# Second spline products in two halves and two PSUM banks, with the rows weighted and scattered by halves

## The edit

The second spline products of a tile go in two halves. Blocks 0 and 1 are summed together along the 16 basis functions into `pv[:, 1, 0:256]`; then, after all 16 sigmoids are done, blocks 2 and 3 (where the tile has them) into another bank, `ring[:, 1, 0, 0:256]`, which `hidden_transposed` also writes and the sigmoids read. Each half has a bias row and a semaphore of its own (`k_low`, `k_mm[1]`), and a 1-column product of zeros carries the second one. VectorE weights the halves one after the other, GpSimd scatters the first half at `k_ylow` and the second at `k_y`. `hidden_transposed(k)` now also waits until the second half of tile k-1 has been weighted.

```diff
@@ -331,6 +331,7 @@
         m_x = [sem(f"m_x_{u}") for u in range(MROWS)]
         k_grec, k_srec, m_grec, m_srec = ([sem(f"{name}_{u}") for u in range(RECS)] for name in (
             "k_grec", "k_srec", "m_grec", "m_srec"))
+        k_low, k_ylow = sem("k_low"), sem("k_ylow")
         k_xT, k_hT, k_st2, k_st, k_cf, k_zn, k_y, k_add, k_added = (
             sem(name) for name in ("k_xT", "k_hT", "k_st2", "k_st", "k_cf", "k_zn", "k_y", "k_add", "k_added"))
 
@@ -755,15 +756,22 @@
                     pool.indirect_dma_start(dst[:, u % n, q, :], None, source[0:rows], bass.IndirectOffsetOnAxis(
                         ap=grec[:, kind, u % RECS, q, 0:1], axis=0)).then_inc(x_sem[u % n], 16)
 
+            def scatter_rows(kind, i, u, q):
+
+                add_sem, src = ((m_add, m_res), (k_add, k_res))[kind]
+                pool.indirect_dma_start(acc_d, bass.IndirectOffsetOnAxis(ap=srec[:, kind, u % RECS, q, 0:1], axis=0),
+                                        src[:, u % 2, q, :], None, compute_op=ALU.add).then_inc(add_sem, 16)
+
             def scatter_add(kind, i, u):
 
-                y_sem, add_sem, added, src = ((m_y, m_add, m_added, m_res), (k_y, k_add, k_added, k_res))[kind]
-                k = i * UNROLL + u
-                pool.wait_ge(y_sem, tile_no(k))
+                k = i * UNROLL + u
+                pool.wait_ge((m_y, k_ylow)[kind], tile_no(k))
                 pool.sem_inc(pool_at, 1)
                 for q in range(Q4):
-                    pool.indirect_dma_start(acc_d, bass.IndirectOffsetOnAxis(ap=srec[:, kind, u % RECS, q, 0:1], axis=0),
-                                            src[:, u % 2, q, :], None, compute_op=ALU.add).then_inc(add_sem, 16)
+                    if kind == 1 and q == 2:
+                        pool.wait_ge(k_y, tile_no(k))
+                        pool.sem_inc(pool_at, 1)
+                    scatter_rows(kind, i, u, q)
 
             def end_of_add(kind, i, u):
                 add_sem, added = ((m_add, m_added), (k_add, k_added))[kind]
@@ -1102,7 +1110,7 @@
                 if wait:
                     dve.wait_ge(route_chain, batch_no(b, ROUTE, step[0]))
 
-            tile_lead(dve, (m_xs, 1), (m_y, 1), (k_y, 1), (k_st2, 1), (k_st, 1), (k_zn, 1), (k_bas[0], G),
+            tile_lead(dve, (m_xs, 1), (m_y, 1), (k_y, 1), (k_ylow, 1), (k_st2, 1), (k_st, 1), (k_zn, 1), (k_bas[0], G),
                       (k_bas[1], 2 * G))
             weight = srec[:].bitcast(F32)
 
@@ -1113,19 +1121,30 @@
                 dve.wait_ge(m_h, tile_no(k, F // P, back=1))
                 dve.tensor_copy(mxs, m_banks[0]).then_inc(m_xs, 1)
 
-            def weighted(kind, i, u):
-
-                k = i * UNROLL + u
-                rec_sem, added, mm_sem, dst, y_sem, y = (
-                    (m_srec, m_added, m_mm, m_res, m_y, m_banks[1]),
-                    (k_srec, k_added, k_mm[1], k_res, k_y, pv[:, 1, :]))[kind]
-                dve.wait_ge(rec_sem[u % RECS], use_no(RECS, i, u, 16))
-                dve.wait_ge(added, tile_no(k, back=2))
-                dve.wait_ge(mm_sem, tile_no(k))
+            def weighted(i, u):
+
+                k = i * UNROLL + u
+                dve.wait_ge(m_srec[u % RECS], use_no(RECS, i, u, 16))
+                dve.wait_ge(m_added, tile_no(k, back=2))
+                dve.wait_ge(m_mm, tile_no(k))
                 for q in range(Q4):
-                    last = dve.tensor_scalar(dst[:, u % 2, q, :], y[:, P * q:P * (q + 1)],
-                                             weight[:, kind, u % RECS, q, 1:2], (1.0, -4.0)[kind], ALU.mult, ALU.mult)
-                last.then_inc(y_sem, 1)
+                    last = dve.tensor_scalar(m_res[:, u % 2, q, :], m_banks[1][:, P * q:P * (q + 1)],
+                                             weight[:, 0, u % RECS, q, 1:2], None, ALU.mult)
+                last.then_inc(m_y, 1)
+
+            def weighted_half(half, i, u):
+
+                k = i * UNROLL + u
+                if half == 0:
+                    dve.wait_ge(k_srec[u % RECS], use_no(RECS, i, u, 16))
+                    dve.wait_ge(k_added, tile_no(k, back=2))
+                dve.wait_ge((k_low, k_mm[1])[half], tile_no(k))
+                y = (pv[:, 1, 0:2 * P], ring[:, 1, 0, 0:2 * P])[half]
+                for x_ in range(2):
+                    q = 2 * half + x_
+                    last = dve.tensor_scalar(k_res[:, u % 2, q, :], y[:, P * x_:P * (x_ + 1)],
+                                             weight[:, 1, u % RECS, q, 1:2], -4.0, ALU.mult, ALU.mult)
+                last.then_inc((k_ylow, k_y)[half], 1)
 
             def basis_functions(z, i, u, steps=None):
 
@@ -1384,7 +1403,7 @@
             basis_functions(0, 0, 1)
             hidden_stats(0, 0)
             copy_rows(0, 1)
-            weighted(0, 0, 0)
+            weighted(0, 0)
             hidden_norm(0, 0)
             with dve.Fori(0, TURNS) as i:
                 with dve.If(i * UNROLL < n_kind[2]):
@@ -1398,13 +1417,14 @@
                         with dve.If(k + 1 < n_kind[1]):
                             hidden_stats(i, u + 1)
                         with dve.If(k + 1 < n_kind[0]):
-                            weighted(0, i, u + 1)
+                            weighted(i, u + 1)
                         with dve.If(k + 2 < n_kind[1]):
                             basis_functions(0, i, u + 2)
                         with dve.If(k + 1 < n_kind[1]):
                             hidden_norm(i, u + 1)
                         with dve.If(k < n_kind[1]):
-                            weighted(1, i, u)
+                            weighted_half(0, i, u)
+                            weighted_half(1, i, u)
 
 
         @blk.tensor
@@ -1456,7 +1476,7 @@
             pe.wait_ge(pv_zeroed, 1)
             pe.wait_ge(wout_loaded, 32)
 
-            tile_lead(pe, (m_xT, 1), (m_h, F // P), (m_mm, 1), (k_xT, 1), (k_hT, 1), (k_mm[0], 1), (k_mm[1], 1))
+            tile_lead(pe, (m_xT, 1), (m_h, F // P), (m_mm, 1), (k_xT, 1), (k_hT, 1), (k_mm[0], 1), (k_mm[1], 1), (k_low, 1))
 
             def rows_transposed(kind, i, u):
                 k = i * UNROLL + u
@@ -1544,6 +1564,7 @@
                 k = i * UNROLL + u
                 pe.wait_ge(k_zn, tile_no(k))
                 pe.wait_ge(k_sig[1], tile_no(k, 2 * G, back=1))
+                pe.wait_ge(k_y, tile_no(k, back=1))
                 for f in range(2):
                     for q in range(Q4):
                         mm = pe.transpose(ring[:, 1, f, P * q:P * (q + 1)], zn[:, q, P * f:P * (f + 1)], identf[:])
@@ -1553,18 +1574,28 @@
                 k = i * UNROLL + u
                 blocks = load_blocks(1, k)
                 pe.wait_ge(k_w1[u % 2], use_no(2, i, u, 16))
-                pe.wait_ge(k_y, tile_no(k, back=1))
-                bias_row(pv[:, 1, :], Q4, kbias[u % RECS][:, F2:], D)
-
-                def products(q):
-                    for g in range(2 * G):
-                        pe.wait_ge(k_bas[1], tile_no(k, 2 * G, g + 1))
-                        mm = pe.matmul(pv[:, 1, P * q:P * (q + 1)], basis[1][g][:, P * q:P * (q + 1)],
-                                       kw[u % 2][:, 2048 + D * g:2048 + D * (g + 1)], start=False, stop=True,
-                                       skip_group_check=True)
-                    return mm
-
-                for_blocks(blocks, products, k_mm[1])
+                pe.wait_ge(k_ylow, tile_no(k, back=1))
+                low, high = pv[:, 1, 0:2 * P], ring[:, 1, 0, 0:2 * P]
+
+                def product(dst, q, g):
+                    return pe.matmul(dst[:, P * (q % 2):P * (q % 2 + 1)], basis[1][g][:, P * q:P * (q + 1)],
+                                     kw[u % 2][:, 2048 + D * g:2048 + D * (g + 1)], start=False, stop=True,
+                                     skip_group_check=True)
+
+                bias_row(low, 2, kbias[u % RECS][:, F2:], D)
+                for g in range(2 * G):
+                    pe.wait_ge(k_bas[1], tile_no(k, 2 * G, g + 1))
+                    for q in range(2):
+                        mm = product(low, q, g)
+                mm.then_inc(k_low, 1)
+                pe.wait_ge(k_sig[1], tile_no(k, 2 * G, 2 * G))
+                bias_row(high, 2, kbias[u % RECS][:, F2:], D)
+                for q in (2, 3):
+                    with pe.If(blocks > q):
+                        for g in range(2 * G):
+                            product(high, q, g)
+                pe.matmul(high[:, 0:1], zeros16[:, 0:P], zeros16[:, 0:1], start=False, stop=True,
+                          skip_group_check=True).then_inc(k_mm[1], 1)
 
             def batches():
                 for s, n, j, b in PROGRAM:
```

## The computation

```python
logits = x @ gate_W
rw, sel = jax.lax.top_k(jax.nn.softmax(logits), 2)          # two experts for each of 4096 tokens
h0 = _layernorm(x[None], kan_ln_g0[:, None, :], kan_ln_b0[:, None, :])      # width 128
basis0 = _rswaf(h0, grid).reshape(E2, T, H * G)             # 8 basis functions: 1024
z = jnp.einsum('eti,eio->eto', basis0, kan_sl_W0) + kan_sl_b0[:, None, :]   # width 256
h1 = _layernorm(z, kan_ln_g1[:, None, :], kan_ln_b1[:, None, :])
basis1 = _rswaf(h1, grid).reshape(E2, T, F2 * G)            # 2048
kan_out = jnp.einsum('eti,eio->eto', basis1, kan_sl_W1) + kan_sl_b1[:, None, :]   # width 128
out = jnp.einsum('eth,te->th', concatenate([mlp_out, kan_out]), w_full)
```

## Baseline

| | |
|---|---|
| time, median of 3 | 968.93 us (968.05 to 972.01) |
| profiled execution | 968.04 us, its span 966.3 us |
| TensorE busy | 805.1 us (83%) |
| ScalarE, GpSimd, VectorE busy | 535.6, 483.0, 444.8 us |
| mean granted TensorE clock | 0.921 of full speed |
| second spline products (L1562) in the chain that ended last | 12% of the span |
| second spline products, VectorE's wait for them (L1126) | 44.3 us in 7 waits |

### Its profile

One profiled execution on the slowest core, in us unless ns is written; L12 is line 12 of the kernel. 1 busy time (PEld: TensorE's weight loads), 2 busy tenths in 40 slices (PEclk: granted clock), 3 DMA queues, 4 the chain that ended last, 5 costly groups with the idle time before them and its releaser, 6 DMA issues.

```text
span 966.3 us, 22796 instructions
## 1 busy us (share of the span) xinstructions
PE 805.1 (83%) x8242; PEld 610.1 (63%) x8243; DVE 444.8 (46%) x1114; ACT 535.6 (55%) x729; POOL 483.0 (50%) x657
## 2 busy tenths in 40 slices
PE   4698878968978889789785696799999999999980
PEld 2456555645655566566562474589888888887870
DVE  7525314316325153344431256356665865777150
ACT  4476645635746556466472336265776766677230
POOL 8232634344246344462446255566578777644532
PEclk9799988988989989799897597799999999999985
DMA  3312130220310302204022505262564455343113
GB/s 71 98 37 60 35 96 2 68 62 1 95 35 13 118 2 74 55 2 129 2 85 42 141 23 130 59 133 43 136 134 129 58 136 129 64 122 65 18 20 103
DMA packets 91059, 68.20 MB, mean 71 GB/s; under 512 B 42894, under 2 KB 83276, under 8 KB 89038
## 3 DMA queue, kind: packets, MB, share of 16 engines
q1 hardware_dynamic: 74014, 55.11, 20.2%
q0 software_dynamic: 16912, 11.35, 8.5%
HBM read 46.86 MB, written 21.37 MB: 71 GB/s over the span
## 4 chain that ended last, share of the span: by engine, by line
PE 61%; issue 10%; ACT 9%; POOL 8%; DVE 6%; another core or an unknown queue 2%; DMA 1%; SPq 0%; DVEq 0%; POOLq 0%; ACTq 0%
PE ring L1528 12%; PE pv L1562 12%; PE pv L1663 10%; PE ring L1497 4%; ACT Pb L954 3%; PE ring L1510 3%; PE ring L1589 3%; PE ring L1630 2%; PE ring L1616 2%; PE ring L1722 2%; PE ring L1607 2%; ACT Pb L938 2%; PE ring L1447 1%; ACT stack L917 1%
## 5 line engine op out<-in xcount | busy, mean ns | idle before, releaser
L765 POOL DMA_INDIRECT acc_d<-stack,srec x84 | 136.5, 1625 | 61.9 <-DVE stack L1126 33.0
L1663 PE MATMUL pv<-Pb,vaug 128*32 128x128 f32 (+3 forms) x2816 | 139.2, 323 | 24.7 <-issue 23.3
L1204 DVE TENSOR_REDUCE maxima<-ring 128x8 f32<-128x1024 f32 x64 | 78.4, 1225 | 157.2 <-PE ring L1589 144.7
L793 POOL TENSOR_SCALAR_AFFINE_SELECT Pb<-Pb 128x1024 f32<-128x1024 f32 x64 | 68.9, 1094 | 151.6 <-ACT Pb L938 145.6
L944 ACT ACTIVATE Pb<-ring 128x768 f32<-128x768 f32 x128 | 99.8, 812 | 75.7 <-PE ring L1616 67.7
L1138 DVE SCALAR_TENSOR_TENSOR stack<-stack 128x512 f32<-128x512 f32 x160 | 104.3, 690 | 70.3 <-ACT stack L917 59.4
L1663 PEld LDWEIGHTS pv<-Pb,vaug 128*32 128x32 f32 x2816 | 83.0, 110 | 71.1 <-issue 55.5
L1528 PE MATMUL ring<-stack 128*128 128x256 f32 x560 | 124.1, 381 | 0.0
L1528 PEld LDWEIGHTS ring<-stack 128*128 128x128 f32 x560 | 105.4, 190 | 18.5 <-issue 4.3
L822 POOL DMA_INDIRECT slot_d<-rec,pos x64 | 62.3, 973 | 97.3 <-DVE pos L1305 80.2
L917 ACT ACTIVATE stack<-ring,kprm 128x512 f32<-128x512 f32 x160 | 108.2, 814 | 0.1
(11 more groups left out here) (246 smaller groups left out, 1268.1 us busy)
## 6 DMA issues: line engine op xcount, KB each, us to landing
stack<-L_ffn_kan_sl_W SPq DMA_DIRECT2D x20, 1024.0 KB
stack<-hl_d SPq DMA_DIRECT2D x24, 256.0 KB
stack<-hl_d SPq DMA_DIRECT2D x24, 128.0 KB
stack<-L_ffn_mlp_W SPq DMA_DIRECT2D x12, 256.0 KB
hl_d<-hi SPq DMA_DIRECT2D x7, 384.0 KB, 2.6
hl_d<-lo SPq DMA_DIRECT2D x7, 384.0 KB, 4.1
Pb<-L_ffn_mlp_W SPq DMA_DIRECT2D x10, 256.0 KB
xb<-L_attn_x SPq DMA_DIRECT2D x9, 256.0 KB
```

The lines of the kernel that those rows point to most:

```text
L765: pool.indirect_dma_start(acc_d, bass.IndirectOffsetOnAxis(ap=srec[:, kind, u % RECS, q, 0:1], axis=0), src[:, u % 2, q, :], None, compute ...
L1204: dve.tensor_reduce(maxima[:, c, 2 * HG * n:2 * HG * (n + 1)].rearrange("p (k j) -> p k j", j=HG), slot(job).rearrange("p k (j q) -> p k j ...
L1663: mm = pe.matmul(pv[32 * j:32 * (j + 1), n // 2 % 2, q0:q0 + w], vaug[:, p, c, head(n, j) // 2, 16 * (n % 2):16 * (n % 2) + 32], src[:, j, ...
```

## A guess before measuring

The prediction took TensorE as the limit in the expert loop. Its terms, -2.4 us at the end, +2.0 in two short tiles and +1.2 for small pieces, summed to +0.8 us: 969.8 us, between 966.0 and 973.5 us.

## On the chip

The kernel now needs 0.93% more time.

| | before | after |
|---|---|---|
| median | 970.36 us (966.55 to 972.01, 10 runs) | 978.91 us (974.34 to 980.70, 10 runs) |
| ratio of the times | | 1.0093, 95% interval 1.0076 to 1.0111 |
| profiled execution, its span | 968.04 us, 966.3 us | 976.55 us, 974.7 us |
| granted TensorE clock, mean | 0.921 | 0.922 |

The change made the kernel slower by 0.93%, some 9 us. The prediction was no measurable change (969.8 us, range 966.0 to 973.5). The clock is the same in both.

A forecast was written before the change was run, and what follows sets the result against it.

The forecast's parts named there:

- The small pieces, forecast at 0.15 us a tile: TensorE's second products: splitting the 0.39 us bias row and adding a 1-column product costs 1.2 us over eight full tiles.
- The prediction's strongest way to slower: Eight full tiles: each bank change and new wait empties TensorE's queue some 0.5 us more, 4 us; about 975 us.
- In a full tile the new wait hides behind 1.72 us of MLP products: Next tile's transposes wait for weighting of this tile's second half, some 0.8 us, hidden behind MLP products: no loss.
- The early scatter: Expert loop: blocks 0 and 1 weighted sooner helps nobody while TensorE is full; no cost was put on scattering them early.
- The two short tiles lose 1.0 us each: Tiles of two blocks, near 772 and 873 us: transposes wait for weighting after the norm, about 1.0 us lost twice.
- The end gains 2.4 us and not 8: Behind the last tile: KAN scatters start near 940.0 instead of 942.47 us, since GpSimd must see the MLP scatter land.

## Looking back

### Why the prediction was wrong

The prediction said no change: 2.4 us gained behind the last tile, 2.0 us lost to a new wait in two short tiles, 1.2 us to small additions on TensorE. The kernel became 0.93% slower (978.91 us beside 970.36). Two steps failed: the small additions were sized four times too small, and the new wait doesn't hide in every full tile. The early scatter of the first half was left out of the sum.

**Main cause.** The change puts work and a wait onto TensorE, which is full in the expert loop, and gets back only one thing at the end. The small pieces (the bias row in two, and a 1-column product of zeros) cost 5.4 us when added alone (ratio 1.0055). The wait of the transposes for the weighting costs 4.3 us when added alone (1.0044). The early scatter of the first half costs some 3.7 us more: with both halves scattered together at the end the changed kernel's ratio falls from 1.0093 to 1.0055. Reordering the products, with the product of zeros, leaves the time at 1.0003, and the zeros alone are 1.0020, so the order may gain some 1.6 us; the two intervals overlap. The four numbers add up to 11.8 us against 9 measured. They needn't add: each has an interval of about ±1.5 us, and in a short tile TensorE stands still anyway. With one scatter, the whole change is only 1.3 us above the kernel with both halves in one bank, without the wait and the early weighting (1.0055 and 1.0042, intervals overlap). So beside the small pieces the second bank and the wait seem to cost little until the early scatter delays what is waited for, though the wait alone cost 4.3 us.

One full tile shows the parts apart. From the transposes behind the fifth KAN tile to those behind the sixth, TensorE took 38.68 us before. It took 39.27 us in each of three kernels with the small pieces (the pieces alone; one bank without the wait; the whole change with one scatter), 39.91 us with the wait alone, and 40.36 us with the whole change.

**The small pieces, forecast at 0.15 us a tile: wrong, a term four times too small.** A full tile's second products took 15.00 us up to the next MLP product instead of 14.39, and the MLP products behind the zeros started the transposes after 1.82 instead of 1.72 us; the shorter first bias row gives 0.1 back. That is 0.6 us a tile. The prediction counted eight tiles in which TensorE is full; seven pay, 4.3 us, since the eighth is the last one, whose end waits for MLP rows to land. In the kernel with the small pieces alone the expert loop was 4.5 us longer and the last KAN scatters came another 0.8 us later behind the sigmoids. The estimate went by the columns of the pieces; it left out what each one costs by breaking a run of fp32 products. Within the run the records start 0.11 us apart. Ahead of a bias row or the zeros that step was 0.21 us, and behind a bias row, from the first fp32 product to the second, it was 0.21 us again; behind the zeros the MLP products took 0.1 us more. So each added piece costs some 0.2 us beside its own time, which was 0.21 us for 256 columns and 0.10 us for one.

The prediction's strongest way to slower was near in size (each change of bank and each new wait some 0.5 us in each full tile), but its cause is not what the runs show: in one bank and without the wait a full tile takes the same 15.00 us.

**In a full tile the new wait hides behind 1.72 us of MLP products: right in most tiles, wrong in three.** It held where the semaphore came at once (third, fourth, seventh and ninth tile: VectorE started 0.04 us after the product's end). In the first, second and sixth tile of the changed kernel VectorE started 2.78, 1.69 and 2.18 us after the recorded end, and TensorE's transposes came 1.7, 0.6 and 1.1 us late. The prediction took the recorded end of a product as the time of its semaphore. The kernel before already showed otherwise, in its second tile:

```profile
674.59 1.88 PE L1497 MATMUL ring<-Pb 128*128 128x512 f32 x4
674.76 0.94 POOL L755 DMA_INDIRECT vaug<-h_d,grec  x1 [0.30 <-issue]
...
676.59 1.12 DVE L1126 TENSOR_SCALAR stack<-pv,srec 128x128 f32<-128x128 f32 x4 [6.76 <-remote]
```

The products' last record ends at 674.76 us here, and the weighting starts at 676.59. It cost nothing then, because nothing on TensorE hung on it. The Trainium skill, Perfetto Trace Analysis, section "Tensor Engine Instruction (MATMUL, LD_WEIGHTS)", says that the profiler only estimates a matmul's end, and that the semaphore follows once PSUM has acknowledged the write. The trace of the changed kernel agrees that the two differ, by 0.01 to 0.02 us mostly and by 1.7 to 2.8 us in three tiles.

**The early scatter was left out, a term put at nothing without a reason.** The prediction saw that scattering the first half early gains nothing at the end and left it there. In the first and sixth tile the early scatter starts 0.3 us behind the fourth gather of MLP rows, 0.8 us before and 0.1 us after the end of the second half. With both halves scattered at the end the time fell by 3.7 us, and the semaphores there came 0.01 us after the product instead of 2.75 and 2.15. The first tile is the clear case: in the seven profiled kernels without an early scatter its semaphore came at most 0.3 us late. In the sixth it varied between 0.01 and 1.7 us without one. That the early scatter costs time is shown by the run; how it holds up a semaphore of TensorE isn't, and one profile of each kernel doesn't show that the whole 3.7 us come this way.

**The two short tiles lose 1.0 us each: right in its mechanism.** TensorE started its transposes at 778.74 us, right behind the second half's weighting that began at 778.09, and no longer at the norm's end. The second short tile shows the size: from the transposes ahead of it to those behind it TensorE took 30.28 or 30.29 us in each of five kernels without the wait and 31.23 or 31.24 us in each of three with it. In the first short tile the same stretch varies between 30.0 and 31.8 us, and its 1.0 us can't be told.

**The end gains 2.4 us and not 8: right.** The KAN scatters wait for the MLP rows to land (2.81 us behind the last MLP scatter), with both halves long weighted. Measured from the last group of sigmoids they start 2.3 us sooner. In this execution 0.6 of that was lost again, as the output copy came 1.7 us sooner. Some 1.4 us of the profiled difference lie ahead of the expert loop (the first transposes at 592.7 instead of 591.3 us); the same point lies between 589.9 and 593.8 us in the six experiments, so this is spread and no effect of the change.

### What to carry to other kernels

On a full TensorE an interruption costs more than its columns: a bias row cut in two and a product of one column, added to each of ten tiles, took 5.4 us, with no more columns than before but ten. Ahead of hanging TensorE on another engine's answer, read in the trace when that engine really starts after the product's end, in every tile and not in one, since delays that cost nothing today become the new wait. Starting a transfer earlier needs a reader who wants it earlier; here nobody did, and with the transfer early the kernel was 3.7 us slower.

### What the runs showed of the hardware

- A semaphore of TensorE can come up to 2.8 us after the recorded end of the product that carries it. In the first nine KAN tiles of the eight profiled executions it came 0.19 us late or more 19 times, always in the first, second or sixth tile and always where the last of four gathers of MLP rows, issued by GpSimd, had started between 2.1 us before and 0.2 us after the product's end. Elsewhere, in the tiles where these gathers came later above all, it came within 0.02 us.
- Of these 19, 15 came 1.8 to 2.0 us after the start of that last gather. Two came only 0.4 us after it. The other two are the first and sixth tile of the changed kernel, 4.8 and 3.3 us after it, where the early scatter follows right behind the gathers; in its second tile the scatter starts 1.0 us after the product's end, and the semaphore keeps to 1.9 us.
- ScalarE, which waits for the MLP product that follows, started at nearly the same time as VectorE (644.51 and 644.47 us in the first tile): what TensorE had finished was reported together. The cause was not tested.
- A product of 1 column and 16 rows in fp16 behind fp32 products took 0.10 us in the chain, came 0.1 us later behind the last fp32 product than another fp32 product would, and added 0.1 us to the fp32 products behind it: 0.3 us in a full tile, 1.9 us over ten tiles when timed alone.
